# The mixture-of-experts stage of a fused network: dimensions as 128 + 64, gates spread by DMA, three sum buffers

## What was changed

The 192 dimensions of the stage's input and output are taken as 128 + 64 in place of 96 + 96. The experts' hidden units and those of the shared expert are laid end to end and cut into 18 tiles of 128. For a hidden tile the 64-row parts of gate and up are two matmuls on partitions 0 to 63 and 64 to 127, the 128-row parts two more. Down works on pairs of hidden tiles: one matmul of 64 columns each, to partitions 0 to 63 and 64 to 127 of one bank (their halves are added on VectorE), and two of 128 columns to another bank. Gates are not spread by matmuls: their transposed rows are stored to DRAM once and loaded per token tile as broadcasts over partitions, into two buffers. Gate and up have three PSUM buffers. The norm centers by a matmul with a centering matrix, and norm and router are written as one software pipeline over the token tiles. Cut to its core:

```diff
-    E, EH = 8, 192
+    E = 8
     G = E + 1
     TW = 94
     NT = N // TW
-    SC = FF // 128
-    NU = E * KD + SC
+    NTILE = N // PAIR
+    HT = (E * D + FF) // 128
+    NPR = HT // 2
+    HI = 64
+    NSLOT = 3 * E // 2 + 1
+    HOME = [4, 5, 7, 6, 4]
...
+            sp.wait_ge(gT_ready, len(HOME))
+            sp.dma_start(gate_rows[:, :], gT[:, :]).then_inc(gT_stored, 16)
+            sp.wait_ge(gT_stored, 16)
+            for i in range(NTILE):
+                if i >= 2:
+                    sp.wait_ge(hid_ready, (i - 1) * HT)
+                for half in range(2):
+                    at, even, odd = gb[:, i % 2, half * 6:half * 6 + 6, :], half * 4, half * 4 + 1
+                    row = lambda e, n: gate_rows[e:e + 3:2, cols(i)].unsqueeze(0).broadcast_to([n, 2, PAIR])
+                    done = gb_loaded[i % 2 * 2 + half]
+                    sp.dma_start(at[:, 0:4:3, :], row(even, 128)).then_inc(done, 16)
+                    sp.dma_start(at[0:HI, 1:5:3, :], row(even, HI)).then_inc(done, 16)
+                    sp.dma_start(at[HI:128, 1:5:3, :], row(odd, HI)).then_inc(done, 16)
+                    sp.dma_start(at[:, 2:6:3, :], row(odd, 128)).then_inc(done, 16)
+                sp.dma_start(gb[:, i % 2, NSLOT - 1, :], gate_rows[E, cols(i)].partition_broadcast(128))\
+                    .then_inc(done, 16)
             sp.wait_ge(loaded, NBIG)
+            for b in range(2):
+                sp.wait_ge(gb_loaded[2 * b], NTILE // 2 * 64)
+                sp.wait_ge(gb_loaded[2 * b + 1], NTILE // 2 * 80)
...
         def _(pe):
-            pe.wait_ge(small, NS)
-            ln.pe(nc, pe, lambda k, i: h[:, k, ds(i * PAIR, PAIR)])
-            with pe.Fori(0, NPAIR) as i:
-                pe.wait_ge(logits, i + 1)
-                pe.wait_ge(xb_ready, i + 1)
-                nc.tensor.sem_inc(gate_asked, 1)
-                for t in range(3):
+            pe.wait_ge(first, 32)
+            def center(i):
+                if i >= 2:
+                    pe.wait_ge(x_ready, i - 1)
+                for o in range(2):
                     for k in range(KD):
-                        mm = nc.tensor.matmul(PS[0:TW, 4, t * G:(t + 1) * G], xb[:, k, t * TW:(t + 1) * TW],
-                                              wr[:, k, :], start=k == 0, stop=k == KD - 1)
+                        mm = nc.tensor.matmul(PS[:, i % 2 * 2 + o, 0:PAIR], cm[:, k, o * 128:(o + 1) * 128],
+                                              h[:, k, cols(i)], start=k == 0, stop=k == KD - 1)
+                mm.then_inc(centered, 1)
+            def var(i):
+                pe.wait_ge(squared, i + 1)
+                if i >= 2:
+                    pe.wait_ge(logvar, i - 1)
+                nc.tensor.matmul(PS[:, 4 + i % 2, 0:PAIR], sums[0:HI, :], sqb[:, i % 2, :], start=True, stop=False)
+                nc.tensor.matmul(PS[:, 4 + i % 2, 0:PAIR], sums[:, :], sqa[:, i % 2, :], start=False, stop=True)\
+                    .then_inc(varred, 1)
+            def router(i):
+                if i == 0:
+                    pe.wait_ge(small, NS)
+                pe.wait_ge(x_ready, i + 1)
+                for t in range(3 * i, 3 * i + 3):
+                    nc.tensor.matmul(PS[0:TW, 6, t * G:(t + 1) * G], xb[0:HI, t * TW:(t + 1) * TW], wrb[:, :],
+                                     start=True, stop=False)
+                    mm = nc.tensor.matmul(PS[0:TW, 6, t * G:(t + 1) * G], xa[:, t * TW:(t + 1) * TW], wra[:, :],
+                                          start=False, stop=True)
                 mm.then_inc(routed, 1)
-            pe.wait_ge(gates_ready, 1)
-            for t in range(NT):
-                mm = nc.tensor.transpose(PS[0:G, t // 5, gcols[t]], gates[:, t, :], C.ident[0:TW, 0:TW])
-            mm.then_inc(turned, 1)
-            pe.wait_ge(gT_ready, 1)
+            for i in range(NTILE + 2):
+                if i < NTILE:
+                    center(i)
+                if 1 <= i <= NTILE:
+                    var(i - 1)
+                if i >= 2:
+                    router(i - 2)
+            def gate_up(H):
+                i, u, b = H // HT, H % HT, H % 3 * 2
+                w = slice(u * 128, (u + 1) * 128)
+                if H == 2:
+                    pe.wait_ge(gT_ready, len(HOME))
+                if H >= 3:
+                    pe.wait_ge(gu_ready, H - 2)
+                nc.tensor.matmul(PS[:, b, 0:PAIR], wb[0:HI, w], xb[0:HI, cols(i)], start=True, stop=False)
+                nc.tensor.matmul(PS[:, b + 1, 0:PAIR], wb[HI:128, w], xb[HI:128, cols(i)], start=True, stop=False)
+                nc.tensor.matmul(PS[:, b, 0:PAIR], wg[:, w], xa[:, cols(i)], start=False, stop=True)\
+                    .then_inc(gate_summed, 1)
+                nc.tensor.matmul(PS[:, b + 1, 0:PAIR], wu[:, w], xa[:, cols(i)], start=False, stop=True)\
+                    .then_inc(up_summed, 1)
+            def turn_gates():
+                pe.wait_ge(gates_ready, 1)
+                for a, bank in enumerate(HOME):
+                    if a == 4:
+                        pe.wait_ge(gT_ready, 1)
+                    for t in range(5 * a, min(5 * a + 5, NT)):
+                        mm = nc.tensor.transpose(PS[0:G, bank, t % 5 * TW:(t % 5 + 1) * TW], gates[:, t, :],
+                                                 C.ident[0:TW, 0:TW])
+                    mm.then_inc(turned, 1)
+            def down(R):
+                i, r = R // NPR, R % NPR
+                if r == 0 and i:
+                    pe.wait_ge(h_ready, i)
+                pe.wait_ge(hid_ready, 2 * R + 2)
+                for o in range(2):
+                    nc.tensor.matmul(PS[HI * o:HI * (o + 1), 7, 0:PAIR], wdb[:, 2 * r + o, :],
+                                     hid[:, (2 * R + o) % 4, :], start=r == 0, stop=r == NPR - 1)
+                for o in range(2):
+                    mm = nc.tensor.matmul(PS[:, 6, 0:PAIR], wda[:, 2 * r + o, :], hid[:, (2 * R + o) % 4, :],
+                                          start=r == 0 and o == 0, stop=r == NPR - 1 and o == 1)
+                mm.then_inc(down_done, 1)
             pe.wait_ge(loaded, NBIG)
-            pe.wait_ge(kept, NPAIR + 1)
-            with pe.Fori(0, NPAIR) as i:
-                cols = ds(i * PAIR, PAIR)
-                def down(u):
-                    if u == 0:
-                        pe.wait_ge(h_ready, i + 1)
-                    pe.wait_ge(hid_ready, i * NU + (u + 2))
-                    for m in range(KD):
-                        if u < E * KD:
-                            w, hd = wd[:, u, m * P:(m + 1) * P], hid[0:P, u % 2, :]
-                        else:
-                            w, hd = wsd[:, u - E * KD, m * P:(m + 1) * P], hid[:, u % 2, :]
-                        mm = nc.tensor.matmul(PS[0:P, 6 + m, 0:PAIR], w, hd, start=u == 0, stop=u == NU - 1)
-                    mm.then_inc(down_done, 1)
-                    return mm
-                for u in range(NU):
-                    g = min(u // KD, E)
-                    if u == g * KD:
-                        pe.wait_ge(hid_ready, i * NU + (max(0, 2 * g - 2) + 1))
-                        nc.tensor.sem_inc(gate_asked, 1)
-                        nc.tensor.matmul(PS[:, 4 + g % 2, 0:PAIR], pick[:, g * 128:(g + 1) * 128], gT[:, cols],
-                                         start=True, stop=True).then_inc(gb_ready, 1)
-                    pe.wait_ge(gu_ready, i * NU + (u + 1))
-                    for b, w in enumerate((wg, wu) if u < E * KD else (wsg, wsu)):
-                        M = P if u < E * KD else 128
-                        at = u * P if u < E * KD else (u - E * KD) * 128
-                        for k in range(KD):
-                            mm = nc.tensor.matmul(PS[0:M, u % 2 * 2 + b, 0:PAIR], w[:, k, at:at + M], x[:, k, cols],
-                                                  start=k == 0, stop=k == KD - 1)
-                    mm.then_inc(gu_summed, 1)
-                    if u >= 2:
-                        down(u - 2)
-                down(NU - 2)
-                down(NU - 1)
+            for R in range(NTILE * NPR):
+                gate_up(2 * R)
+                gate_up(2 * R + 1)
+                if R == 0:
+                    turn_gates()
+                if R:
+                    down(R - 1)
+            down(NTILE * NPR - 1)
...
+            def silu(H):
+                act.wait_ge(gate_summed, H + 1)
+                if H >= 3:
+                    act.wait_ge(gu_ready, H - 2)
+                nc.scalar.activation(sg[:, H % 3, :], PS[:, H % 3 * 2, 0:PAIR], ACT.Silu).then_inc(silu_ready, 1)
...
+            for i in range(NTILE + 1):
+                if i < NTILE:
+                    square(i)
+                if i:
+                    root(i - 1)
             act.wait_ge(shifted, 1)
             nc.scalar.activation(pr[:, :, :], pr[:, :, :], ACT.Exp).then_inc(exped, 1)
             act.wait_ge(al_in, 1)
             nc.scalar.activation(al[:, :], al[:, :], ACT.Exp, scale=-1.0).then_inc(al_exp, 1)
```

(200 more changed lines are left out.)

## What the kernel has to compute

```python
x = _layernorm(h)
probs = jax.nn.softmax(x @ router_w, axis=-1)
gates, idx = jax.lax.top_k(probs, TOPK_ROUTED)
gates = gates / jnp.sum(gates, axis=-1, keepdims=True)
dense_g = jnp.sum(jax.nn.one_hot(idx, n_exp, dtype=x.dtype) * gates[..., None], axis=-2)
g = jax.nn.silu(jnp.einsum('bsd,edh->bseh', x, w_gate))
u = jnp.einsum('bsd,edh->bseh', x, w_up)
expert_out = jnp.einsum('bseh,ehd->bsed', g * u, w_down)
routed = jnp.einsum('bse,bsed->bsd', dense_g, expert_out)
shared = jax.nn.silu(x @ ws_gate) * (x @ ws_up) @ ws_down
alpha = jax.nn.sigmoid(x @ sg_w + sg_b)
h = h + alpha * shared + (1.0 - alpha) * routed
```

## The kernel as it stood

| | us |
|---|---|
| median of 3 runs | 4,202.18 (4,192.22 to 4,228.98) |
| profiled execution | 4,191.77 |
| its span | 4,190.1 |
| TensorE busy | 3,559.5 (85%) |
| VectorE busy | 2,389.1 (57%) |
| ScalarE busy | 1,614.8 (39%) |
| GpSimd busy | 1,524.0 (36%) |

### One profiled run, no edit

The page is one execution under the profiler, slowest core; times in us unless marked ns, Lnnn a source line. Parts: engine busy times, 40 slices in busy tenths (PEclk is TensorE's granted clock), DMA queues, the critical chain, the costliest instruction groups (busy, mean ns, idle before and its releaser), DMA issues. The chain is left out here.

```text
span 4190.1 us, 61136 instructions
## 1 busy us (share of the span) xinstructions
PE 3559.5 (85%) x21849; PEld 2629.8 (63%) x21849; DVE 2389.1 (57%) x2731; ACT 1614.8 (39%) x3666; POOL 1524.0 (36%) x1036
## 2 busy tenths in 40 slices
PE   5757789989999999999975999997999999975494
PEld 1444466766666666666653666664777777753493
DVE  0232299999999999999973222222354555534001
ACT  2111366666666666666641111111233333322120
POOL 0000066666666666676640000001233333310303
PEclk8667899999999999999996999997799999976797
DMA  2000122232223222332212000000222222210593
GB/s 70 0 0 0 65 90 89 89 103 92 89 89 103 92 89 89 103 105 94 93 67 51 0 0 0 0 0 21 86 72 76 84 74 73 84 44 32 165 260 100
DMA packets 119480, 296.69 MB, mean 71 GB/s; under 512 B 22643, under 2 KB 72339, under 8 KB 118748
## 3 DMA queue, kind: packets, MB, share of 16 engines
q1 hardware_dynamic: 110716, 287.84, 20.9%
q0 software_dynamic: 8640, 7.14, 0.7%
HBM read 277.78 MB, written 17.03 MB: 70 GB/s over the span
## 5 line engine op out<-in xcount | busy, mean ns | idle before, releaser
L917 POOL TENSOR_TENSOR ssm_hc<-ssm_hs,ssm_cb 128x1128 f32<-128x1128 f32 x384 | 989.8, 2578 | 491.6 <-DVE ssm_hs L983 478.0
L983 DVE TENSOR_TENSOR_SCAN ssm_hs<-ssm_da,PS 128x1128 f32<-128x1128 f32 x384 | 958.8, 2497 | 18.1 <-ACT ssm_da L837 1.2
L694 PE MATMUL PS<-ssm_hc,all_identity 128*128 128x282 f32 x3088 | 837.8, 420 | 69.1 <-DVE ssm_gt L988 56.2
L694 PEld LDWEIGHTS PS<-ssm_hc,all_identity 128*128 128x128 f32 x3088 | 595.3, 197 | 266.4 <-DVE ssm_gt L988 63.8
L837 ACT ACTIVATE ssm_da<-ssm_dt,ssm_vc 128x282 f32<-128x282 f32 x1544 | 682.2, 518 | 101.1 <-DVE ssm_hs L983 100.5
L975 DVE TENSOR_TENSOR PS<-PS,ssm_bb 128x1128 f32<-128x1128 f32 x385 | 506.1, 1315 | 0.0
L1752 POOL TENSOR_TENSOR att_wvt<-att_tilt,att_v 128x512 f32<-128x512 f32 x192 | 202.3, 1054 | 503.5 <-PE PS L1549 500.8
L1545 PE MATMUL PS<-att_eT,att_wvt 128*128 128x141 f32 x1536 | 288.7, 311 | 0.0
L1276 DVE TENSOR_TENSOR moe_gu<-moe_sg,PS 96x282 f32<-96x282 f32 (+1 forms) x176 | 78.5, 446 | 368.6 <-ACT moe_sg L1203 368.6
L1203 ACT ACTIVATE moe_sg<-PS 96x282 f32<-96x282 f32 (+1 forms) x176 | 70.9, 403 | 482.8 <-PE PS L1172 482.8
L1545 PEld LDWEIGHTS PS<-att_eT,att_wvt 128*128 128x128 f32 x1536 | 212.6, 193 | 51.2 <-issue 19.4
(11 more groups left out here) (353 smaller groups left out, 5638.3 us busy)
## 6 DMA issues: line engine op xcount, KB each, us to landing
ssm_cb<-ssm_rows SPq DMA_DIRECT2D x132, 564.0 KB, 7.3
ssm_bb<-ssm_rows SPq DMA_DIRECT2D x132, 564.0 KB, 3.6
att_rb<-att_rows SPq DMA_DIRECT2D x256, 211.5 KB
sw_wi<-in_sw_wi SPq DMA_DIRECT2D x36, 576.0 KB, 5.4
sw_wo<-in_sw_wo SPq DMA_DIRECT2D x36, 576.0 KB, 6.6
sw_slots<-sw_zero SPq DMA_DIRECT2D x54, 96.0 KB, 1.8
sw_xt<-sw_slots SPq DMA_DIRECT2D x37, 96.0 KB, 3.8
sw_slots<-sw_yt POOLq DMA_DIRECT2D x36, 96.0 KB, 4.2
```

The costliest lines, as they stand in the source:

```text
L694: mm = nc.tensor.matmul(y, C.ident[:, :], hc[u % RB][:, i * PAIR:(i + 1) * PAIR], start=q == 0 and i == 0, stop=q == UC - 1 and i == SQ - 1)
L917: nc.gpsimd.tensor_tensor(hc[u % RB][:, :], hs[u % RB][:, :], cb[p][:, SQ * q:SQ * q + SQ, :].rearrange("p a t -> p (a t)"), ALU.mult).the ...
L983: nc.vector.tensor_tensor_scan(out=hs[u % RB][:, :], data0=da[u % RB][:, :], data1=dbx[u % 2], initial=0.0, op0=ALU.mult, op1=ALU.add).the ...
```

## A guess before measuring

TensorE's instruction stream was taken to bound the expert stage's loop. From 4,202 us, 163 came off for the loop and 15 for norm and router, and 9 went on for the gates' trip: 4,033 us, range 3,970 to 4,090.

## On the chip

The edit saved 4.0% of the run time.

| | before | after |
|---|---|---|
| median, us | 4,199.24 (4,192.22 to 4,228.98, 4 runs) | 4,035.53 (4,023.05 to 4,045.39, 4 runs) |
| profiled execution, us | 4,191.77 | 4,023.05 |
| its span, us | 4,190.1 | 4,021.3 |
| expert stage in it, us | 641.5 | 481.8 |

The ratio of the times is 0.9598, with a 95% interval of 0.9549 to 0.9646: 4.0% faster. The expert stage is read from its first load to the first load of the next stage: 2,214.0 to 2,855.5 us before, 2,224.5 to 2,706.3 us after. It is 159.7 us shorter, and holds nearly all of the difference. The stages around it have the same code and differ in these two executions by 10.5 us one way ahead of it and 19.1 us the other way in the last stage.

The account below looks back on a forecast made before the run.

Parts of the forecast that it names:

- The loop: Loop over eight token tiles: fewer TensorE instructions, 72 pairs of hidden tiles at 5.6 us, 403 us, 163 less than 566.
- Two halves at once, and the changes between them: In the loop: a half-array instruction at 0.65 of a whole one, six changes per pair at 0.15 us each.
- The gates' trip through DRAM: Between gates and loop: storing and reloading gate rows, little of it hidden, 9 us more; later loads have time.
- the 195 us that the prediction gave for broadcasts that hold it up: Gate broadcasts, slower-kernel case: 15 MB at 78 GB/s without overlapping TensorE, 195 us more, 4,228 us; chance of slower 0.02.
- The failed step: Normalization and router ahead of the loop: pipelining per tile cuts alternating waits, about 42 us in place of 57, 15 less.

## Afterwards

### Why the prediction was right, and where its steps were not

The prediction was 4,033 us and the measured time 4,035.53. The direction and its reason were right: behind the gates TensorE is the bound, and the stage got shorter by the instructions that TensorE no longer issues. The main cause is the packing of the hidden units: they are cut into 18 tiles of 128 per token tile, where 16 tiles of 96 and six of 128 stood before. With four empty hidden tiles put back, the part of the stage behind the gates took 490.1 us in place of 403.4, which is 86.7 of the 171.5 us that this part had lost. But the close total is partly luck: the part behind the gates was forecast to lose 154 us and lost 171.5, the part ahead of it to lose 15 and it gained 11.8, so two errors of 17.5 and 26.8 us worked against each other.

**The loop: mechanism right, gain undersized.** The prediction took 163 us off for the instructions that TensorE no longer issues and put 9 us on for the gates' trip through DRAM, 154 in all. Measured from the end of the gates to the end of the stage, 574.9 us became 403.4, so 171.5 less. A token tile of the loop went from 70.3 us to 48.8, 172 us over eight; the instructions so gave 9 us more than forecast. What this part takes beyond its eight token tiles grew by 0.5 us, from 12.5 to 13.0, where 9 were forecast for the trip. The runs divide the 21.5 us of a token tile so:

- four hidden tiles fewer: 10.8 us (86.7 us over eight token tiles, with four empty ones put back);
- no spreading of gates by matmul: nine of them, each 0.66 to 0.67 us up to the next matmul and 0.08 us more on that one in the kernel before, make 6.7 us. With 13 spreading matmuls per token tile put back in the changed kernel the part behind the gates took 469.4 us, 66.0 more;
- halves of the array (matmuls on 64 rows or 64 columns, two at a time on different halves): 2.4 us. With them padded to whole arrays this part took 422.5 us, 19.1 more;
- the rest, about 1.6 us, was not separated. The kernel before ran the four hidden tiles on whole arrays, at 4 x 12 x 0.237 = 11.4 us by the price of a whole instruction, which would leave about 1.

**Two halves at once, and the changes between them.** The prediction priced an instruction on half of the array at 0.65 of a whole one (0.237 us) and a change between half and whole at 0.15 us: 5.6 us for a pair of hidden tiles, with twelve whole instructions, twelve halves and six changes. A pair takes 5.42 us (48.8 us over nine pairs). Both prices were off, and they nearly cancel: two neighbouring halves start 0.01 us apart and take 0.235 us together, so 0.5 of a whole one each, and a change takes 5.42 - 12 x 0.237 - 6 x 0.235 = 1.17 us over six, 0.19 us each. The six changes so eat 1.17 of the 1.4 us that running two at a time saves. With the 64-row matmuls of both hidden tiles put side by side, four changes per pair remain, and this part took 376.2 us, 27.2 less. The Trainium skill, on the page "TensorEngine Tiling (Array Packing)", in Key Properties, says that a change of the tiling mode, other than a change of tile, drains TensorE. The trace fits that: the first weight load behind a change starts only with its matmul, and a change costs 0.19 us. The same page of the Trainium skill, in Theoretical Speedup, gives up to a factor of two where the small dimension is at most 64; two halves side by side show it here (0.235 us for both), and the loop as a whole does not (5.42 us against 5.71 with whole arrays).

**The gates' trip through DRAM: cost 9 us expected, about 3 found.** The prediction let little of the trip be hidden. Behind the gates the changed kernel needs 403.4 us where eight token tiles at 48.8 are 390.4, so 13.0 us of starting up; before it was 574.9 - 8 x 70.3 = 12.5. VectorE does wait 13.6 us for the first broadcast, but TensorE has the gate and up sums of four hidden tiles done by the time it can go on, two of them while the gates were still being computed, and is idle for only 4.7 us. With the gates spread by 13 matmuls per token tile and no trip, a token tile took 57.5 us and the start 469.4 - 8 x 57.5 = 9.4 us, so the trip costs between 3 and 4 us. That the later loads have a whole token tile's time was right: no other wait for them shows in the trace, and the loop's pairs take 5.42 us whether the gates come by DMA or not. So the broadcasts ran beside TensorE; the 195 us that the prediction gave for broadcasts that hold it up did not come.

**The failed step: norm and router.** They were to get 15 us shorter, 42 in place of 57, by being pipelined over the token tiles; the 42 was worked out from no count. Up to the end of the gates the stage got 11.8 us longer, 66.6 to 78.4 us. The prediction saw the waits that the pipeline removes and not what it gives TensorE to do. TensorE's idle time in this part did fall, from 30.8 to 9.1 us, but its busy time rose from 35.8 to 69.3 us, and norm and router became bound by TensorE. Three things add to that busy time:

- 208 instructions in place of 160: a centering matrix of 256 columns needs eight instructions per token tile where the mean needed four, and the first two hidden tiles are moved here.
- The 64- and 128-row pieces of variance and router in turn, with eight changes between half and whole per token tile. With all halves padded to whole arrays, and the same 208 instructions, the part took 65.6 us, 12.8 less. At the lower clock a token tile of norm and router then took 7.9 us in place of 8.9, so by estimate the halves account for some 8 of the 12.8 us over eight token tiles; the rest is put down to the clock, which was 0.72 in that execution and 0.61 in the changed kernel's.
- The clock: it was granted at 0.54 of full speed from 2,245 to 2,293 us, near the lower of its two levels (1.2 and 2.4 GHz), although TensorE is busy for 47.9 of the 48.2 us there. The matmuls of a token tile of norm and router take 8.9 us at the lower level and about 5.0 at the full one (2.1 for centering, 1.35 for the variance, 1.6 for the router), so each token tile that ran at the lower level cost 3.9 us more of TensorE.

The part up to the gates varies with the clock: in three other executions with the same norm and router it took 82.5 to 84.1 us, at 0.56. The share of each of the three in the 11.8 us was not measured. Why the clock was granted so low while TensorE was busy is not settled by these runs; neither the old norm and router ahead of the new loop nor a version of them that keeps the full clock was tried.

**The three buffers.** The prediction gave them no share, and rightly so: with two, the part behind the gates took 403.2 us against 403.4 with three, in the one execution that was measured.

### To carry to other kernels

Where one engine is busy through a loop, count its instructions and price each from the timeline by the distance between starts; here that forecast 163 us for the instructions where 172 were measured. Half-array matmuls run two at a time, but every change between half and whole cost 0.19 us here, with a weight load that was not hidden, so put them side by side in long runs, or leave them out where the moved columns are few (nine in the router). Do the same count for the parts that look idle: a pipeline that removes waits can turn a stretch bound by waits into one bound by the engine, at whatever clock that stretch is granted.

### What the runs showed of the hardware that was not expected

- A matmul on nine rows counts as one on part of the array: between whole ones it takes 0.67 us for its two instructions, where two whole instructions take 0.475.
- On whole arrays the weight loads (0.19 us each) are hidden behind the matmuls: four whole instructions take 0.95 us. The first load behind a change is not.
- TensorE was granted 0.54 of its clock from 2,245 to 2,293 us, in which it was busy 99% of the time, with the matmuls of norm and router, and 1.00 in the loop from 2,321 us on.
